# A decoder's first ten batches get a schedule of their own, and fewer constant products run ahead of its first turn

**Trace summary.** The page is one execution under the profiler, slowest core; times in us unless marked ns, Lnnn a source line. Parts: engine busy times, 40 slices in busy tenths (PEclk is TensorE's granted clock), DMA queues, the critical chain, the costliest instruction groups (busy, mean ns, idle before and its releaser), DMA issues. The chain is left out here.

```text
span 1305.2 us, 32420 instructions
## 1 busy us (share of the span) xinstructions
PE 1121.2 (86%) x10463; PEld 847.1 (65%) x10463; DVE 980.2 (75%) x3177; ACT 847.8 (65%) x2536; POOL 597.3 (46%) x901
## 2 busy tenths in 40 slices
PE   3888899989898988887399979999999989998796
PEld 2566667667676766554399955555555566777796
DVE  4577988989898988887555568888888855665365
ACT  2787888888788888655255526766766744543464
POOL 2233333443535353444544375555655212556277
PEclk9899999999999999999599989999999989999898
DMA  6100000000001000001233221103000000001673
GB/s 220 47 14 9 14 18 18 22 28 19 29 18 32 14 22 14 20 19 32 67 92 93 80 87 54 40 24 100 24 21 14 1 3 1 18 19 41 181 206 86
DMA packets 70739, 60.75 MB, mean 47 GB/s; under 512 B 10398, under 2 KB 61090, under 8 KB 70192
## 3 DMA queue, kind: packets, MB, share of 16 engines
q1 hardware_dynamic: 62048, 42.73, 11.6%
q0 software_dynamic: 6368, 12.63, 3.2%
q10 hardware_dynamic: 2160, 3.34, 0.8%
HBM read 42.36 MB, written 16.75 MB: 45 GB/s over the span
## 5 line engine op out<-in xcount | busy, mean ns | idle before, releaser
L853 PE MATMUL e_bank_turned<-c_matrices,e_probs 128*128 128x128 f32 x1024 | 162.7, 282 | 38.7 <-ACT e_probs_t L1044 37.3
L1044 ACT ACTIVATE e_probs_t<-e_bank_turned 128x512 f32<-128x512 f32 x256 | 155.0, 606 | 57.5 <-PE e_bank_turned L853 55.5
L778 POOL TENSOR_TENSOR e_rstd<-e_var_eps,c_minus_half 128x1 f32<-128x1 f32 x128 | 71.0, 570 | 223.5 <-DVE e_var_eps L1145 221.1
L853 PEld LDWEIGHTS e_bank_turned<-c_matrices,e_probs 128*128 128x128 f32 x1024 | 114.2, 143 | 81.7 <-issue 75.4
L1246 DVE TENSOR_REDUCE e_neg_max<-e_bank_scores 128x4 f32<-128x512 f32 x160 | 109.5, 684 | 33.8 <-PE e_bank_scores L904 33.3
L1080 ACT ACTIVATE e_probs<-e_scores,e_neg_max 128x128 f32<-128x128 f32 x384 | 124.4, 419 | 5.2 <-DVE e_neg_max L1277 4.8
L1892 ACT ACTIVATE d_probs_t<-d_bank_turned 128x512 f32<-128x512 f32 x128 | 78.6, 614 | 62.6 <-PE d_bank_turned L1763 61.9
L781 POOL TENSOR_TENSOR e_k_by_place<-e_q_k_k,c_matrices 128x512 f32<-128x512 f32 x64 | 66.5, 1039 | 77.4 <-DVE e_q_k_k L1286 73.7
L863 PE MATMUL e_bank_mix<-e_probs_t,e_values 128*32 128x128 f32 x2048 | 81.8, 281 | 19.3 <-ACT e_probs_t L1044 19.2
L1075 ACT ACTIVATE e_probs<-e_scores 128x512 f32<-128x512 f32 x128 | 81.3, 635 | 22.7 <-DVE e_scores L1274 21.8
L1763 PEld LDWEIGHTS d_bank_turned<-c_matrices,d_probs 128*128 128x128 f32 x512 | 55.0, 141 | 56.6 <-issue 52.2
(11 more groups left out here) (327 smaller groups left out, 3219.1 us busy)
## 6 DMA issues: line engine op xcount, KB each, us to landing
streamed<-in_s_up SPq DMA_DIRECT2D x35, 258.0 KB
sorted_rows<-scratch_sorted SPq DMA_DIRECT2D x71, 64.0 KB, 1.8
scratch_expert_out<-m_y SPq DMA_DIRECT2D x71, 64.0 KB
sorted_rows<-scratch_sorted SPq DMA_DIRECT2D x39, 65.0 KB
up<-in_m_up SPq DMA_DIRECT2D x1, 2064.0 KB
e_xT<-in_xT SPq DMA_DIRECT2D x32, 64.0 KB, 1.8
e_x_in<-in_x SPq DMA_DIRECT2D x32, 64.0 KB, 2.0
e_ctxT<-in_ctxT SPq DMA_DIRECT2D x32, 64.0 KB
```

Of the source, the lines that this page charges most:

```text
L778: nc.gpsimd.tensor_tensor(rstd[slot][:], ve[slot][:], c["minus_half"][:, 0:1], ALU.pow).then_inc(rstd_ready[kind], 1)
L853: last = nc.tensor.transpose(turned_bank[:, j * P:(j + 1) * P], pr[k % 3][:, j, :], c["ident"][:])
L1044: nc.scalar.activation(pt[k % 4][:], turned_bank[:], ACT.Copy).then_inc(probs_t_ready, 1)
```

**Timings so far.**

| | before |
|---|---|
| median of three runs | 1305.93 us (1300.85, 1305.93, 1305.97) |
| profiled execution: time, span | 1307.44 us, 1305.2 us |
| busy share of the span: TensorE, VectorE, ScalarE, GpSimd | 86%, 75%, 65%, 46% |
| last products of the experts' phase | 748.50 us |
| first turn of probabilities of the decoder (line L1763) | 774.12 us |
| last turn of probabilities | 1053.6 us |

**Computes.**

```python
# first layer's experts, the two picked ones weighted and added, then layernorm ("x4")
comb = jnp.einsum('tke,tk->te', jax.nn.one_hot(topi, E, dtype=x.dtype), w)
...
out = jnp.einsum('eth,te->th', eo, comb)
...
x = _layernorm(x + _L0_ffn_ref(x, ...), axis=-1)
# second layer's self-attention: 16 heads of 8, rotary embedding, causal softmax
qkv = x @ w_qkv
...
Q = apply_rope(Q)
K = apply_rope(K)
attn = jnp.einsum('bqhd,bkhd->bhqk', Q, K) * scale
...
attn = jax.nn.softmax(attn, axis=-1)
out = jnp.einsum('bhqk,bkhd->bqhd', attn, V).reshape(B, S, dim)
return out @ w_proj + b_proj
...
x = _layernorm(x + _L1_attn_ref(x, ...), axis=-1)
```

**Patch.** Ten stages take their tick from a new function `front`: for some of the first ten batches a table gives the tick, for the others `due` does, with the offset of before. Gathers 3 to 9 come 9 to 1 ticks later, joins 2 to 7 one to four ticks later, x4 of batch 0 one tick earlier and of batches 1 to 5 later, and likewise for the other stages. The work of a batch is the same. Constant products are issued at ten ticks in place of seventeen, five of them (ticks -14 to -10) around the first transpose and five at -7 to -2.

```diff
--- before.py
+++ after.py
@@ -1625,6 +1625,22 @@
     sp.dma_start(e["bo"][:], d["n_bo"].partition_broadcast(P)).then_inc(e["loaded"], 16)
 
 
+FILL = dict(gather=(-25, {3: -4, 4: 1, 5: 3, 6: 6, 7: 8, 8: 10, 9: 12}), fourth=(-17, {2: -5, 3: 2, 4: 4, 5: 7, 6: 10, 7: 12}),
+            x4=(-13, {0: -14, 1: -6, 2: 0, 3: 3, 4: 5, 5: 8}), x4_bo=(-13, {1: -5, 2: 1, 3: 4, 4: 6, 5: 9, 6: 12}),
+            turn=(-10, {2: 1, 3: 4}), x4T=(-9, {2: 2, 3: 5}), qkv=(-8, {1: 0, 2: 3, 3: 5}), halves=(-7, {1: 0, 2: 4, 3: 6}),
+            v=(-7, {1: 0, 2: 3, 3: 6}), rotate=(-6, {1: 1, 2: 5, 3: 7}))
+
+
+def front(tick, stage):
+
+    offset, own = FILL[stage]
+    for n, first in own.items():
+        if tick == first:
+            return n
+    n = due(tick, offset)
+    return None if n in own else n
+
+
 def phase_decode(nc, c, d, keep, scr, xT_all, experts1, recur):
 
 
@@ -1702,7 +1718,7 @@
                         .then_inc(gathered[b % 4], 16)
 
             for tick in TICKS:
-                if (b := due(tick, -6)) is not None:
+                if (b := front(tick, "rotate")) is not None:
                     pool.wait_ge(halves_ready, b + 1)
                     if b >= 2:
                         pool.wait_ge(scores_done, b - 1)
@@ -1715,18 +1731,18 @@
                     pool.wait_ge(var5_ready, b + 1)
                     nc.gpsimd.tensor_tensor(rstd[4 + b % 4][:], ve[4 + b % 4][:], c["minus_half"][:, 0:1], ALU.pow)\
                         .then_inc(rstd5_ready, 1)
-                if (b := due(tick, -13)) is not None:
+                if (b := front(tick, "x4_bo")) is not None:
                     pool.wait_ge(x4_ready, b + 1)
                     if b >= 7:
                         pool.wait_ge(joined5, b - 6)
                     nc.gpsimd.tensor_tensor(x4_bo[b % 7][:], x4[b % 2][:], c["l_bo"][:], ALU.add).then_inc(x4_bo_ready, 1)
-                if (b := due(tick, -17)) is not None:
+                if (b := front(tick, "fourth")) is not None:
                     pool.wait_ge(var4_ready, b + 1)
                     nc.gpsimd.tensor_tensor(rstd[b % 4][:], ve[b % 4][:], c["minus_half"][:, 0:1], ALU.pow)\
                         .then_inc(rstd4_ready, 1)
                 if (b := due(tick, -26)) is not None and b in (12, 22):
                     pool.drain()
-                if (b := due(tick, -25)) is not None:
+                if (b := front(tick, "gather")) is not None:
                     gather(b)
                 if tick == 104:
                     pool.drain()
@@ -1795,7 +1811,7 @@
                     turn(tick - 1)
                 if g != 1 and 2 <= tick < UNITS_ALL + 2:
                     weigh(tick - 2)
-                if (n := due(tick, -8)) is not None:
+                if (n := front(tick, "qkv")) is not None:
                     pe.wait_ge(x4T_ready, n + 1)
                     if n >= 4:
                         pe.wait_ge(mix_scaled, n - 3)
@@ -1816,7 +1832,7 @@
                     else:
                         pe.wait_ge(x5T_ready, n - 2)
                     nc.tensor.transpose(act_bank[:, 0:P], mix[n % 2][:], c["ident"][:]).then_inc(mix_turned, 1)
-                if (n := due(tick, -10)) is not None:
+                if (n := front(tick, "turn")) is not None:
                     pe.wait_ge(x4_ready, n + 1)
                     if n >= 5:
                         pe.wait_ge(mixT_ready, n - 4)
@@ -1847,7 +1863,7 @@
                     for k in range(G):
                         last = nc.tensor.transpose(vec_bank[:, k * P:(k + 1) * P], ot[n % 2][:, k * P:(k + 1) * P], c["ident"][:])
                     last.then_inc(mix_back, 1)
-                if -21 <= tick < -4:
+                if tick in (-14, -13, -12, -11, -10, -7, -6, -5, -3, -2):
                     stream(nc, c, turned_bank[:, 0:2 * P])
                 if tick == UNITS_ALL + 4:
                     pe.wait_ge(probs_t_ready, UNITS_ALL)
@@ -1872,14 +1888,14 @@
                             last = nc.scalar.activation(pr[tick % 3][:, j, :], quad[:, 0, j * P:(j + 1) * P], ACT.Exp,
                                                         bias=nmax[0][:, j:j + 1], scale=1.0)
                         last.then_inc(probs_ready, 1)
-                if (b := due(tick, -7)) is not None:
+                if (b := front(tick, "v")) is not None:
                     act.wait_ge(v_done, b + 1)
                     nc.scalar.activation(va[b % 4][:, :, 0:DH], act_bank[:, 0:P].rearrange("p (h d) -> p h d", d=DH), ACT.Copy)\
                         .then_inc(v_ready, 1)
                 if (b := due(tick, 10)) is not None:
                     act.wait_ge(mix_turned, b + 1)
                     nc.scalar.activation(mixT[b % 2][:], act_bank[:, 0:P], ACT.Copy).then_inc(mixT_ready, 1)
-                if (b := due(tick, -9)) is not None:
+                if (b := front(tick, "x4T")) is not None:
                     act.wait_ge(x4_transposed, b + 1)
                     nc.scalar.activation(x4T[b % 2][:], act_bank[:, 0:P], ACT.Copy).then_inc(x4T_ready, 1)
                 if tick == UNITS_ALL + 5:
@@ -1922,13 +1938,13 @@
                     nc.vector.tensor_tensor(mix[b % 2][:].rearrange("p (h d) -> p h d", d=DH),
                                             vec_bank[:].rearrange("p (h c) -> p h c", c=VC)[:, :, 0:DH],
                                             bcast(rs[b % 2][:], DH), ALU.mult).then_inc(mix_scaled, 1)
-                if (b := due(tick, -7)) is not None:
+                if (b := front(tick, "halves")) is not None:
                     dve.wait_ge(qk_done, b + 1)
                     if b >= 2:
                         dve.wait_ge(rotated, b - 1)
                     nc.vector.tensor_tensor(halves[b % 2][:], vec_bank[:].rearrange("p (a u) -> p a u", u=P), c["rope"][:],
                                             ALU.mult).then_inc(halves_ready, 1)
-                fifth, fourth = due(tick, 11), due(tick, -17)
+                fifth, fourth = due(tick, 11), front(tick, "fourth")
                 if fourth is not None:
                     b = fourth
                     dve.wait_ge(x3_loaded[b % 4], (b // 4) * 16 + 16)
@@ -1973,7 +1989,7 @@
                     nc.vector.scalar_tensor_tensor(
                         out=sub4[b % 2][:], in0=y[1][b % 4][:], scalar=route["weights"][:, b, 1:2], in1=sub4[b % 2][:],
                         op0=ALU.mult, op1=ALU.add).then_inc(joined4, 1)
-                if (b := due(tick, -13)) is not None:
+                if (b := front(tick, "x4")) is not None:
                     dve.wait_ge(rstd4_ready, b + 1)
                     if b >= 2:
                         dve.wait_ge(x4_bo_ready, b - 1)
```

**Predicted.** The prediction took GpSimd's queue of gathers, with TensorE's row of constant products, to bound the fill. 6 us won less 2.5 given back and 0.5 for the clock gave about 3 us gain: 1302.5 us, range 1298.0 to 1307.0.

**Effect.** The edit hardly moved the run time (+0.34%).

The changed kernel takes 1309.89 us (median of 32 runs, 1306.62 to 1314.45) where the kernel before took 1305.9 us beside it. The ratio is 1.0034, with a 95% interval of 1.0024 to 1.0045: slower by about 4.4 us by the ratio, 4.0 us by the medians. The forecast was 1302.5 us, with 1298.0 to 1307.0 as its range.

What follows compares the result with a forecast made beforehand.

Steps and rivals of the forecast that it cites:

- the lead: At the decoder's first turn: the first maximum comes at about 766.2 in place of 772.21, some 6 us earlier.
- The given-back term: Behind the first maximum: some 4 us of VectorE's and 1.7 us of TensorE's work move there, costing 2 to 3 us.
- the clock's term: With fewer constant products, TensorE's granted clock, 0.51 at 755 to 760, may stay low longer, for some 0.5 us.
- The strongest way to the other side: At the first turns: TensorE at half clock, VectorE waiting for powers behind gathers; 9 us lost against 6, about 1309 us.
- the slack of one window: First 9 us of turns: VectorE busy 7.28, TensorE 7.74, GpSimd 7.92 us; slack, but less than comes in.

**Why the forecast missed: work moved out of the fill cost more than the slack it was set against.**

**Main cause.** The change makes the first maximum of the decoder's turns start 5.6 us earlier, but the first 16 units behind it then take 43.9 us in place of 33.0, so 10.9 us are paid for 5.6 won. Of the 10.9 us, 8.0 are there at TensorE's full clock, through work and waits that now lie behind the first maximum; 2.8 are TensorE's half clock between the first turns. The kernel measured about 4.4 us slower (ratio 1.0034, 1.0024 to 1.0045), and its phase is 4.3 us longer at the end. With the clock held at full speed by five more constant products the phase was 1.0 us longer than before. So the lead was spent on moved work and waits alone, and most of what is left as net loss at the end of the phase, 3.3 of 4.3 us, went with the half clock.

**The sum, term by term, at the end of the phase.** The forecast was 6 us won, 2.5 given back and 0.5 for the clock. Measured were 5.6 won, 6.6 given back (8.0 at the sixteenth unit, of which 1.4 came back later) and 3.3 for the clock. The misses are 4.1, 2.8 and 0.4 us, together the 7.3 us between 3 us of gain and 4.3 us of loss. The sum also gives 1302.9 us from 1305.93, where the forecast says 1302.5; that is small beside the rest.

**The lead was forecast rightly.** The forecast said that GpSimd's gathers of batches 3 and 4 and TensorE's row of constant products hold the first batch back, and that the first maximum would come some 6 us earlier. It came 14.16 us after the phase's start in place of 19.79. The cut of the constant products does its part, but only together with the new ticks: with all seventeen put back beside them the first maximum came after 16.46 us, and the kernel took 1316.39 us; with the cut alone it came after 19.80 us.

**The given-back term was mis-sized: 2 to 3 us forecast, 8.0 us at full clock.** This is the step that failed; the clock's term below is the second. The forecast set some 4 us of moved vector work and 1.7 us of TensorE's against the idle time of the first 9 us of turns, as if idle time of an engine could be filled. The traces show VectorE busy 34.9 us in those 16 units in place of 28.7, 6.1 us more, and idle 6.2 us in place of 4.3 even at full clock: the 8.0 us are these 6.1 and 1.9. The moved work is what the forecast counted, two joins, two x4 and one product of halves. It was longer than 4 us because three halves of joins now ran beside GpSimd's rotations and took 0.83 to 1.07 us in place of 0.35; with two of them moved away VectorE was busy 4.3 us more than before. And hardly any of it went into idle time. Work on constants at ticks 1 to 4 of the kernel before, which made VectorE 4.3 us busier, made the stretch 3.3 us longer (36.3 in place of 33.0) and the kernel slower, 1.0025 times (1.0006 to 1.0045), though up to some 1.9 us of the 3.3, by estimate, may be the half clock that came with it. In the kernel before, the trace names TensorE for 1.9 of VectorE's 4.3 us of idle time, and ScalarE or VectorE for 2.9 of TensorE's 4.4: each batch is a chain through all of them, and work put in front of a maximum can delay what hangs on it.

**What the 8.0 us are made of is only partly resolved.** The table puts the products q, k, v of batch 2 into tick 3, together with batch 1's scores, and the users of the products into ticks 3 and 4. With those products at tick 2 the stretch was 0.95 us shorter. With most of the arithmetic of the joins of batches 3 to 7 left out it was 1.7 us shorter for 1.5 us of vector work, though the phase in the end was not. With the joins moved away from GpSimd's rotations VectorE was busy 1.8 us less, yet the stretch stayed at 41.07 us. So that cost is real but was not on the path there, and vector work taken away does not always give its length back. The forecast also feared GpSimd, which gets four gathers within eight ticks; in the stretch of the changed kernel GpSimd was idle 16 of 43.9 us, and none of the waits of VectorE, TensorE and ScalarE is put down to it. The products of TensorE that were moved, the order in which it meets them, and the vector work were not separated further.

**The clock's term was mis-sized and misplaced: 0.5 us forecast in the fill, 2.8 us measured between the first turns.** The forecast feared fewer constant products. With the fewer products alone, and the ticks of before, nothing changed (1.0003, 0.9973 to 1.0032). The granted clock fell behind the first maximum, to 0.50 from about 772.3 to 779.1 us. In the 6.3 us ahead of the fall TensorE had been busy 3.46 us, and the clock fell within its wait of 1.48 us for a shifted score that stood behind a moved join. Five constant products at ticks 0 to 3 kept the clock at 1.00 and took 2.8 us off the stretch, twice over (41.0 and 41.1 us against 43.9 and 43.8), and 3.3 and 2.8 us off the phase. The Trainium skill, in TensorE: Matmul & The Clock Gate, Part 1, says that the gate follows how busy the array has been recently and knows two levels, 1.2 and 2.4 GHz; the windows at 1.00 and 0.50 agree. As a difference of whole times the share is not settled: 1308.99 against 1306.82 us side by side, with intervals of the ratios that overlap (1.0033 to 1.0069 and 1.0018 to 1.0056).

**The strongest way to the other side had the right time and half the mechanism.** It said that about 9 us would be lost against 6 won and the time be 1309 us, because TensorE is at half clock when the turns begin and VectorE stands at x4 for powers queued behind gathers. The clock was full when the turns began and fell 7 us later, and VectorE's waits in the stretch were for TensorE's scores (4.1 us) and products (4.0 us); no wait for a power is among them. So that its time came out is partly luck. The measured 0.34% slower lies in the forecast's likeliest class, within 0.5% (0.69), but on the other side of zero from its middle and outside its range. Slower by over 0.5% had a chance of 0.09 only. The middle was at 1302.5 us because the forecast took the slack of one window for room.

**What to carry to other kernels.**

A fill that waits on one engine is a cheap place for the work of the others. Taking work out of it to start sooner pays only if the stage behind has room on its chain; idle time of an engine in a window was no such room here. Count what each engine will do in the first units, and set that against the lead. Look also at the granted clock of those units: here it dropped to half just when VectorE and ScalarE began to hang on TensorE, and five constant products were enough to keep it up.

**What the runs showed of the hardware that was not expected.**

- The granted clock fell to 0.50 with no long idle time before it: no wait of TensorE in the 6 us ahead was over 0.85 us, and the fall came some 0.8 us into one of 1.48 us. In the kernel before a window with less work, 0.42 of 2 us at 768 to 770, was followed by no fall. The fall came in both executions of the changed kernel that were profiled.
- Half a join of VectorE beside a rotation of GpSimd takes two to three times as long (0.77 to 1.07 us in place of 0.35). The first two rows are of the changed kernel, the other two of the one with joins over 8 of 128 columns:

```profile
787.51 1.04 POOL L1728 TENSOR_TENSOR d_k_by_place<-d_q_k_rotated,c_matrices 128x512 f32<-128x512 f32 x1
787.62 1.07 DVE L1989 SCALAR_TENSOR_TENSOR d_sub<-d_second,keep_weights,d_sub 128x128 f32<-128x128 f32 x1
...
782.05 1.07 DVE L1992 SCALAR_TENSOR_TENSOR d_sub<-d_second,keep_weights,d_sub 128x8 f32<-128x8 f32 x1
782.06 1.04 POOL L1728 TENSOR_TENSOR d_k_by_place<-d_q_k_rotated,c_matrices 128x512 f32<-128x512 f32 x1
```

The whole join's half ends at 788.69, 0.14 us behind GpSimd's operation, and alone takes 0.35 us. The narrow one ends at 783.12, 0.02 us behind GpSimd's, takes the same 1.07 us, and alone 0.23 us. So the length is a wait for GpSimd's operation, not a slower pace; that is also why making the joins narrow took away so little. The Trainium skill, in SBUF — State Buffer, SBUF: two separate sides, says that an instruction of VectorE with two inputs in SBUF and one of GpSimd that reads SBUF lock the same pair of ports, and that whichever starts first has it for the whole instruction while the other waits. These rows agree, and so does the run with the joins a tick later, where the one outside the rotation was short.
